# Search for the row maxima with two bf16 parts, for two heads beside each other in the halves of the array

**Trace summary.** How to read it: one execution, slowest core, us unless ns; L and a number is a source line. 1 busy time by engine, 2 the same in 40 slices (tenths; PEclk the granted TensorE clock), 3 DMA queues, 4 the chain that set the end, 5 groups by cost and what they waited for, 6 DMA issues and landing times. The chain is left out here.

```text
span 2924.7 us, 47776 instructions
## 1 busy us (share of the span) xinstructions
PE 2681.2 (92%) x13756; PEld 972.6 (33%) x13756; DVE 2086.8 (71%) x3901; ACT 1625.5 (56%) x1812; POOL 288.7 (10%) x240
## 2 busy tenths in 40 slices
PE   6699899799999699898999998899999889999989
PEld 3322222223223323232233265323222432222356
DVE  5688688688883588687788431688888678888531
ACT  2066566566666156566666722267667427676621
POOL 3200000000002300000000020300000310000110
PEclk9599999899999789999999999899999979999999
DMA  6700400400000810303000000622422142424100
GB/s 200 108 5 5 50 6 6 49 4 8 6 6 22 132 36 9 45 8 42 8 8 8 19 23 1 133 30 35 55 33 34 62 76 35 55 34 55 43 9 22
DMA packets 91596, 111.61 MB, mean 38 GB/s; under 512 B 29168, under 2 KB 62448, under 8 KB 91376
## 3 DMA queue, kind: packets, MB, share of 16 engines
q1 hardware_dynamic: 90272, 108.84, 21.2%
q10 hardware_dynamic: 1232, 1.57, 0.2%
HBM read 73.57 MB, written 27.10 MB: 34 GB/s over the span
## 5 line engine op out<-in xcount | busy, mean ns | idle before, releaser
L991 DVE TENSOR_REDUCE mxa<-ps 128x1 f32<-128x512 f32 (+1 forms) x2880 | 1784.4, 677 | 313.0 <-PE ps L685 309.4
L928 ACT ACTIVATE Ea<-ps 128x1024 f32<-128x1024 f32 (+1 forms) x1440 | 1399.6, 1021 | 683.5 <-PE ps L847 682.7
L685 PE MATMUL ps<-Ka,Qa 96*128 (+1 forms) x3072 | 1038.1, 385 | 154.6 <-DVE mxa L991 79.3
L847 PE MATMUL ps<-Qa,Ka 99*128 (+2 forms) x2880 | 864.7, 383 | 8.8 <-DMA Qa<-mrowa 4.0
L860 PE MATMUL ps<-Ea,Va 128*32 128x512 f32 (+1 forms) x5760 | 769.9, 607 | 2.2 <-ACT Ea L928 2.2
L685 PEld LDWEIGHTS ps<-Ka,Qa 96*128 (+1 forms) x3072 | 244.8, 99 | 946.6 <-DVE mxa L991 408.2
L847 PEld LDWEIGHTS ps<-Qa,Ka 99*128 (+2 forms) x2880 | 271.0, 99 | 412.3 <-issue 69.2
L724 POOL TENSOR_TENSOR hT<-hT,inverse 64x512 f32<-64x512 f32 (+1 forms) x64 | 81.3, 1270 | 1930.0 <-DMA inverse<-inversesa 1895.6
L860 PEld LDWEIGHTS ps<-Ea,Va 128*32 128x32 f32 (+1 forms) x5760 | 113.5, 108 | 296.9 <-issue 286.0
L936 ACT ACTIVATE mrowa<-ps 12x512 bf16<-12x512 f32 x64 | 37.6, 587 | 147.1 <-PE ps L830 139.6
L414 PE MATMUL ps<-hT,wf1d 128*128 128x512 f32 x256 | 114.9, 605 | 4.0 <-ACT hidd L469 3.8
(11 more groups left out here) (73 smaller groups left out, 999.0 us busy)
## 6 DMA issues: line engine op xcount, KB each, us to landing
q_partsa<-partsd SPq DMA_DIRECT2D x32, 384.0 KB, 2.7
Qa<-q_partsa SPq DMA_DIRECT2D x48, 256.0 KB, 14.0
Qa<-q_partsa SPq DMA_DIRECT2D x96, 128.0 KB, 5.9
Ka<-k_partsa SPq DMA_DIRECT2D x96, 128.0 KB, 6.5
k_partsa<-partsd SPq DMA_DIRECT2D x30, 384.0 KB, 2.7
hT<-O SPq DMA_DIRECT2D x128, 64.0 KB
inverse<-inversesa SPq DMA_DIRECT2D x64, 128.0 KB
Ka<-k_partsa SPq DMA_DIRECT2D x24, 256.0 KB, 17.5
```

The lines of the kernel that those rows point to most:

```text
L685: last = eng.matmul(ps[:, bank(place(v, k)), i * a.KBW[kb]:(i + 1) * a.KBW[kb]], Q[0:KQ, ds(j % 2, 1), h, ds(b * BLK + qt * P, P)].rearran ...
L847: last = eng.matmul(ps[0:a.KW[s], h, :], K[0:KQ + KM, ds(j % 2, 1), h, s * P:s * P + a.KW[s]].rearrange("p a t -> p (a t)"), Q[0:KQ + KM, ...
L928: eng.activation(E[0:a.KW[s], ebuf(s), 2 * p:2 * p + 2, :], ps[0:a.KW[s], 2 * p:2 * p + 2, :], ACT.Exp, scale=SCALE).then_inc(s_ex, 1)
L991: eng.tensor_reduce(to, of, AX.X, ALU.max).then_inc(s_max, 1)
```

**Old kernel.**

| | before |
|---|---|
| median of three runs | 2925.91 us |
| span of the profiled execution | 2924.7 us |
| TensorE matmul (PE) busy | 2681.2 us (92%), 13756 instructions |
| TensorE weight load (PEld) busy | 972.6 us (33%) |
| VectorE (DVE) busy | 2086.8 us (71%) |
| ScalarE (ACT) busy | 1625.5 us (56%) |
| GpSimd (POOL) busy | 288.7 us (10%) |
| mean granted TensorE clock | 0.952 |

**Computes.**

```python
def _attend(q, k, v):
    scores = jnp.einsum('bhqd,bhkd->bhqk', qh, kh) / jnp.sqrt(jnp.float32(DK))   # 16 heads, DK = 16
    w = jax.nn.softmax(scores, axis=-1)
    ctx = jnp.einsum('bhqk,bhkd->bhqd', w, vh)
...
h = _layernorm(x, ln1_g, ln1_b)
q, k, v = jnp.split(h @ in_proj_w.T + in_proj_b, 3, axis=-1)
x = x + _attend(q, k, v) @ out_proj_w.T + out_proj_b
...                                    # attention on the context, MLP
x = x + gated attention of each half on itself, of each half on the other, MLP
```

**Modification.** The search uses two parts of each number (four products, 64 rows) where it used three (six products, 96 rows); its stacked rows are put first. Heads 0 and 1 of a stage have these 64 rows in partitions 0 to 63, heads 2 and 3 in partitions 64 to 127, with the two remaining products in 32 to 63 and the maxima in rows 0 to 2; for heads 2 and 3 the rows between are zero and the scores contract over all 128. The order of the searches alternates between the two sides, and two of them are issued one behind the other, between the two pairs of scores, the rest after the weighing. The loads are split by side (24 DMAs a stage for 12), the maxima are laid by two DMAs for one, and the loops over units and stages are written out.

```diff
@@ -29,10 +29,18 @@
-Q_PARTS = (0, 0, 0, 1, 1, 2)
-K_PARTS = (0, 1, 2, 0, 1, 0)
-KQ = len(Q_PARTS) * DK
+Q_PARTS = (0, 0, 1, 1, 0, 2)
+K_PARTS = (0, 1, 0, 1, 2, 0)
+SEARCHED = 4
+HALF = P // 2
 KM = 3
+ROWS = [[DK * r for r in range(6)], [HALF + DK * r for r in range(SEARCHED)] + [DK * (r - 2) for r in range(SEARCHED, 6)]]
+M_ROW = (6 * DK, 0)
+SCORED = (6 * DK + KM, P)
 class Attention:
...
@@ -623,7 +632,7 @@
                 mx = sb("mx" + tag, [P, a.NI, a.NKB], FP32, tmp)
                 nm = sb("nm" + tag, [P, a.NI], FP32, tmp)
                 nr = sb("nr" + tag, [P, 2, a.NI], FP32, tmp)
-                mp = sb("mp" + tag, [P, KM, a.NI], BF16, tmp)
+                mp = sb("mp" + tag, [P, 2, KM, a.NI // 2], BF16, tmp)
                 mrow = sb("mrow" + tag, [KM * HG, BLK], BF16, tmp)
...
@@ -649,7 +658,7 @@
                 searches = a.KT - a.AHEAD
-                AHEAD_CUTS = (0, a.L // 6, a.L // 6 + 5, a.L)
+                AHEAD_CUTS = (0, 2, 8, a.L)
                 FLIP = a.L // 3
                 INVERT = a.L + (a.NA - a.L) * 4 // searches
                 PART_AT = (0, 0, 1, 1, 2)
...
@@ -675,16 +684,22 @@
                 def stage_block(u):
                     return u // a.NB, u % a.NB
+                def search_of(k):
+                    side, k = k % 2, k // 2
+                    return 2 * side + k // a.NS, k % a.NS
                 def find_max(eng, v, k):
                     j, b = stage_block(v)
-                    h, n = k // a.NS, k % a.NS
+                    h, n = search_of(k)
+                    p0 = h // 2 * HALF
                     narrow = n >= TB * a.FULL
                     kb = a.FULL if narrow else n % a.FULL
                     for i, qt in enumerate(range(TB) if narrow else (n // a.FULL,)):
                         last = eng.matmul(ps[:, bank(place(v, k)), i * a.KBW[kb]:(i + 1) * a.KBW[kb]],
-                                          Q[0:KQ, ds(j % 2, 1), h, ds(b * BLK + qt * P, P)].rearrange("p a t -> p (a t)"),
-                                          K[0:KQ, ds(j % 2, 1), h, kb * BLK:kb * BLK + a.KBW[kb]].rearrange("p a t -> p (a t)"),
+                                          Q[p0:p0 + HALF, j % 2, h, b * BLK + qt * P:b * BLK + (qt + 1) * P],
+                                          K[p0:p0 + HALF, j % 2, h, kb * BLK:kb * BLK + a.KBW[kb]],
                                           start=True, stop=True)
                     return last
...
@@ -727,12 +742,15 @@
                 def _(eng):
                     def load(j, par):
                         for r in range(len(Q_PARTS)):
-                            for buf, src, part in ((Q, qd, Q_PARTS[r]), (K, kd, K_PARTS[r])):
-                                eng.dma_start(buf[DK * r:DK * (r + 1), par, :, :].rearrange("p a h t -> p (a h) t"),
-                                              src[j, :, part, :].rearrange("a (h f) t -> f (a h) t", f=DK)).then_inc(s_qk, 16)
+                            for side in range(2):
+                                p0 = ROWS[side][r]
+                                for buf, src, part in ((Q, qd, Q_PARTS[r]), (K, kd, K_PARTS[r])):
+                                    eng.dma_start(buf[p0:p0 + DK, par, 2 * side:2 * side + 2, :],
+                                                  src[j, 2 * side * DK:(2 * side + 2) * DK, part, :]
+                                                  .rearrange("(h f) t -> f h t", f=DK)).then_inc(s_qk, 16)
                     def loaded(j):
-                        return 16 * 2 * len(Q_PARTS) * (j + 1)
+                        return LOADED * (j + 1)
                     def stage_pair(i, last=False):
                         for par in range(2):
...
@@ -765,8 +782,13 @@
                     stage.clear_before(eng)
                     eng.memset(V[:, :, :, :], 1.0).then_inc(s_ones, 1)
                     eng.wait_ge(s_ones, 1)
-                    eng.memset(K[KQ:KQ + KM, :, :, :], 1.0).then_inc(s_ones, 1)
-                    eng.wait_ge(s_ones, 2)
+                    for buf in (Q, K):
+                        eng.memset(buf[0:2 * DK, :, 2:HG, :], 0.0).then_inc(s_ones, 1)
+                    eng.wait_ge(s_ones, 3)
+                    for side in range(2):
+                        eng.memset(K[M_ROW[side]:M_ROW[side] + KM, :, 2 * side:2 * side + 2, :], 1.0).then_inc(s_ones, 1)
+                    eng.wait_ge(s_ones, 5)
                     def values(c, base):
                         k0, k1 = c * a.VC, min((c + 1) * a.VC, a.KT)
...
@@ -828,7 +850,7 @@
                         free_bank(v, r)
                         for t in range(TB):
                             last = eng.matmul(ps[0:KM * HG, bank(r), t * P:(t + 1) * P],
-                                              mp[:, :, :].rearrange("p m (h t) -> p (m h) t", h=HG)[:, :, t], identb[:, :],
+                                              mp[:, :, :, :].rearrange("p s m (h t) -> p (s m h) t", h=2)[:, :, t], identb[:, :],
                                               start=True, stop=True)
                         last.then_inc(s_flip, 1)
...
@@ -845,8 +867,8 @@
                             eng.wait_ge(s_ex, event + p - 1)
                         for h in range(2 * p, 2 * p + 2):
                             last = eng.matmul(ps[0:a.KW[s], h, :],
-                                              K[0:KQ + KM, ds(j % 2, 1), h, s * P:s * P + a.KW[s]].rearrange("p a t -> p (a t)"),
-                                              Q[0:KQ + KM, ds(j % 2, 1), h, ds(b * BLK, BLK)].rearrange("p a t -> p (a t)"),
+                                              K[0:SCORED[p], j % 2, h, s * P:s * P + a.KW[s]],
+                                              Q[0:SCORED[p], j % 2, h, b * BLK:(b + 1) * BLK],
                                               start=True, stop=True)
                         last.then_inc(s_sc, 1)
...
@@ -865,10 +887,10 @@
                         n = u * a.EV
-                        eng.wait_ge(s_laid, 16 * (u + 1))
+                        eng.wait_ge(s_laid, 32 * (u + 1))
                         for s in range(a.KT):
                             if s < searches:
-                                lo, hi = (a.L + (a.NA - a.L) * (s + i) // searches for i in range(2))
+                                lo, hi = (a.L + 2 * ((a.NA - a.L) // 2 * (s + i) // searches) for i in range(2))
                                 beside = [(u + 1, k) for k in range(lo, hi)] if left >= 1 else []
                             else:
                                 lo, hi = AHEAD_CUTS[s - searches:s - searches + 2]
...
@@ -877,11 +899,9 @@
                                 eng.wait_ge(s_qk, LOADED * ((u + 2) // a.NB + 1))
                             free = None if first and s == 0 else n
                             scores(u, s, free, 0)
-                            for v, k in beside[:1]:
+                            for v, k in beside[:2]:
                                 search(v, k)
                             scores(u, s, free, 1)
-                            for v, k in beside[1:2]:
-                                search(v, k)
                             if s > 0:
                                 weigh(u, s - 1, before, first)
                             elif not first:
...
@@ -908,12 +927,11 @@
                     eng.wait_ge(s_vb, v_tiles)
                     if modulation:
                         eng.wait_ge(modulation.s_moved, modulation.N)
-                    eng.wait_ge(s_ones, 2)
+                    eng.wait_ge(s_ones, 5)
                     unit(0, first=True)
                     unit(1)
-                    with eng.Fori(1, a.U // 2 - 1) as i:
-                        unit(2 * i)
-                        unit(2 * i + 1)
+                    for u in range(2, a.U - 2):
+                        unit(u)
                     unit(a.U - 2, left=1)
                     unit(a.U - 1, left=0)
                     weigh(a.U - 1, a.KT - 1, a.U * a.EV - 2, False)
...
@@ -932,15 +950,16 @@
                         eng.wait_ge(s_flip, u + 1)
                         if later(u, 1):
-                            eng.wait_ge(s_laid, 16 * u)
+                            eng.wait_ge(s_laid, 32 * u)
                         eng.activation(mrow[:, :], ps[0:KM * HG, bank(0 if last else FLIP), :], ACT.Copy).then_inc(s_rows, 1)
                     def lay_rows(u):
                         j, b = stage_block(u)
                         eng.wait_ge(s_rows, u + 1)
-                        eng.dma_start(Q[KQ:KQ + KM, ds(j % 2, 1), :, ds(b * BLK, BLK)].rearrange("p a h t -> p (a h) t"),
-                                      mrow[:, :]).then_inc(s_laid, 16)
+                        for side in range(2):
+                            eng.dma_start(Q[M_ROW[side]:M_ROW[side] + KM, j % 2, 2 * side:2 * side + 2, b * BLK:(b + 1) * BLK],
+                                          mrow[side * KM * 2:(side + 1) * KM * 2, :]).then_inc(s_laid, 16)
                     def move_out(u):
```

(27 more changed lines are left out.)

**Forecast.** TensorE was taken to set the pace: pairs save 0.44 us a step, three more switches take back 0.27 to 0.36, leaving 0.08 to 0.17 us, or 60 to 120 us in 720 steps. Forecast 2840 us, between 2730 and 2930.

**Effect.** Slower: a run takes 3.8% more time than it did.

The changed kernel takes 3037.78 us (median of four runs, 3034.59 to 3040.89) against 2926.48 us before (median of four, 2923.27 to 2932.8): a ratio of 1.0376, 95% interval 1.0361 to 1.0391. It is 111.3 us slower where some 86 us less were forecast.

The account below looks back on a forecast made before the run.

Parts of the forecast that it names:

- What bounds the kernel: In a step of the attention, TensorE is never idle and sets the pace; VectorE waits 0.35 us of each 2.84 us step.
- The price of a change of split: Between searches, whole-array scores and column-split weighing, three more switches a step at 0.09 to 0.12 us take back 0.27 to 0.36 us.
- The saving of the pairs: In each step's searches, if a pair streams together, two of four streams of 0.22 us leave: 0.44 us.
- The size of the gain, had both pairs run together: Over 720 steps, 0.08 to 0.17 us saved a step, or 60 to 120 us.
- The strongest way to be slower: Three switches a step at 0.16 us, 0.48 against 0.44 us saved, plus uneven VectorE feeding: about 2965 us; chance of slower 0.14.
- The written-out loops: Unrolled loops spare index arithmetic that TensorE hardly waits for; fetching more instructions was expected to stay hidden; no time given.

**Why the prediction was wrong.**

The forecast was 2840 us, faster, by a sum over one step (four heads by one tile of 128 keys, 720 of them in the kernel): two pairs of searches, each pair streaming together in the two halves of TensorE's array, take off 0.44 us, and three more changes of the array's split (between matmuls over 64 rows, those over 99 or 128, and the four column groups of the weighing) give 0.27 to 0.36 us back. The kernel became 111.3 us slower, 3037.78 us. (The prediction speaks of seven starts of matmuls 0.22 us apart; its row has eight, at seven such distances, which changes nothing in the sum.)

**The main cause.** The changed search alternates with the scores at another height of the array (64 rows against 99 and 128), which adds three changes of split to a step at 0.10 us each. Against that only one of the two pairs runs together, since the second search of the pair between the scores needs a PSUM bank that VectorE is still reducing. A step went from 2.84 to 3.02 us; 0.18 us x 720 steps are 130 us, and against the kernel before with nothing but its loops written out (2902.56 us) the changed kernel is 135.2 us slower. Less the 24.5 us that the written-out loops save, the 130 us leave 105 of the 111.3 measured.

**What bounds the kernel: right.** The prediction held that TensorE sets the pace. It never rested in a step of before, and with TensorE slower by 0.18 us a step VectorE waited 114 us more for searches (423.3 against 309.4 us) at the same work.

**The price of a change of split: right.** It was read from the trace before, at the two borders of the column-split weighing, as 0.09 to 0.12 us. It was measured by itself: the search over 64 rows alone, unpaired and in the old places, with written-out loops, has four changes more a step, and its step took 3.24 us against 2.84 us for written-out loops alone, 0.10 us each. The kernel took 3187.04 against 2902.56 us, in one run and with more time at the lower clock (mean granted clock 0.936 against 0.947). In the trace the weight load, 0.2 us ahead of its matmul where the height stays, starts with its matmul where it changes, and lasts 0.09 to 0.11 us. The Trainium skill, "TensorEngine Tiling (Array Packing)", Key Properties, says that changing the tiling mode (not just the tile) drains TensorE; the traces agree that a change costs, at 0.10 us. Whether these 0.10 us are the load that is no longer hidden or a drain of about that length was not told apart.

**The saving of the pairs: wrong, the step that failed.** The sum took both pairs as running together, two streams of 0.22 us saved, on the condition that a pair does, and no term stood for a wait of TensorE for a bank. Behind the weighing this is so: 0.39 us for two searches. Between the scores the two starts are 0.31 us apart, more than the 0.22 us of unpaired ones. So the four searches saved 0.22 and lost 0.09 us: 0.13 us against three changes at 0.10 us, a loss. The prediction did say that a pair fills two of three banks, but drew from it only that VectorE would idle, and did not follow it to the second search of the next pair. It could have been worked out: a pair's first result is there 0.4 us after its start, one reduction takes 0.68 us by its row, so its bank is free some 1.1 us after the pair's start, while the next pair stands 0.86 us behind it (starts 501.82 and 502.68 us; its second weight load began at 502.99). Two runs show this cause. With VectorE reading half of each tile and TensorE's program unchanged, that pair took 0.43 instead of 0.70 us, the step 2.76 us and the kernel 2861.86 us, 176 us less. With full reductions and the pair issued behind all four scores, which gives VectorE the time and spares one change, the step took 2.61 us and the kernel 2840.27 us, 2.9% under the kernel before. That this is the forecast's number is chance: it is another order of the step, with one change less.

**The size of the gain, had both pairs run together: too large.** With the wait taken away the changed kernel (2861.86 us) is 41 us under the one with only its loops written out, where the sum gave 60 to 120 us and the forecast 86. The step itself came out at 2.76 us, the upper end of the 2.67 to 2.76 us of the sum; and not all of the 720 steps hold four searches, as the last unit of each attention has none.

**The strongest way to be slower: wrong in its reason.** It named changes that cost 0.16 us each, with uneven feeding of VectorE on top, 2965 us in all. They cost 0.10 us, and the kernel was slower all the same, since TensorE waited for a bank that VectorE was still reducing.

**The written-out loops: underrated.** The forecast gave them nothing, and the reading that TensorE hardly waits for index arithmetic holds inside a step (2.84 us with and without). Yet alone they took the kernel from 2927.1 to 2902.56 us; units (four heads by 512 queries) of 46.92 to 47.38 us became 46.30 us. Part of that lies at the start of a unit, where TensorE needed 0.96 to 1.16 us from its searches to the first scores and needs 0.65 us with written-out loops. Whether it was index arithmetic, the branch or the fetching of instructions was not told apart.

**What to carry to other kernels.**

When small matmuls are paired in halves of the array, count the changes of height they cause as well as the streams they save, and group matmuls of one height: here a change cost 0.10 us and a pair saved 0.22 us, so a pair that stands alone between matmuls of another height gains next to nothing. Follow the result banks of a pair through the engine that empties them: two matmuls run together only if the second one's bank, too, is free by then. The sign in the trace is a row of its own for the second one's weight load, with the emptying engine as its releaser.

**What the runs showed of the hardware beyond what was expected.**

- 64-row matmuls in the two halves of the array, into two banks, ran in the time of one: two in 0.39 us, a single one 0.39 us; with the second bank still under reduction the two took 0.70 us. The Trainium skill, "TensorE: Matmul & The Clock Gate", Part 3, tells of tiles at different rows running together; these runs agree.
- A matmul over 64 rows between matmuls over 99 cost 0.32 us of TensorE's line where one over 96 rows cost 0.22 us: fewer rows made it dearer. 96 and 99 rows behind each other, like 99 and 128 rows with the pair moved behind the scores (four in 1.04 us), showed no such cost.
